# Packed score visits, and attention outputs normalised by rows

### Which function is being tuned?

```python
xn = _layernorm(x)
# attention
Q, K, V = ((xn @ w).reshape(batch, seq, 16, 16) for w in (qw, kw, vw))
Q, K = rope(Q, freq), rope(K, freq)              # then (batch, head, seq, 16)
score = Q @ swapaxes(K, -1, -2) / sqrt(float16(256))
weights = softmax(score - 1e10 * (1 - tril(ones)))
merged = transpose(weights @ V, (0, 2, 1, 3)).reshape(batch, seq, 256)
attn = merged @ ow
# experts
scores = sigmoid(_l2norm(xn) @ _l2norm(gate_w).T)
topk_scores, topk_idx = top_k(scores, 8)
combine = sum(one_hot(topk_idx, 16) * (topk_scores / sum(topk_scores))[..., None], axis=1)
y = einsum('neh,ehd->ned', silu(xn @ w_gate) * (xn @ w_up), w_down)
ffn = einsum('ned,ne->nd', y, combine) + (silu(xn @ sw_gate) * (xn @ sw_up)) @ sw_down
out = x + attn + ffn
```

### What was edited?

The 16 visits of the first pass become 10. Two groups of block 1 share a visit, and so do block 2 of one group and block 0 of the same group; block 3 stays alone. VectorE masks both diagonals of a packed visit in one operation. The visits are spread over the units 2 to 15.

The outputs of the attention stay in the layout in which the products leave them, with four heads of a group on partitions 0 to 15 of each quarter and the denominator on partition 16. The denominators go by DRAM to a tile of 128 partitions, are inverted there, go by DRAM again and are broadcast to all partitions of their head; VectorE multiplies. The upper 16 partitions of each quarter receive a copy of the outputs; ScalarE rounds that copy to 16 bits, and GpSimd subtracts it from the whole, so that one operand carries high and low part. The transposes and the split of the merged rows are gone, and the projection moves from unit 2 to unit 9.

```diff
-MAXES = [(i, g) for i in range(NT) for g in range(NG)]
-FIRST_MAXES = [(i, g) for half in range(2) for i in range(NT) for g in (2 * half, 2 * half + 1)]
-NMAX = len(MAXES)
-ROWS_BY_VECTOR = (1, 2)
-MASKED = [k for k, (i, g) in enumerate(MAXES) if i in ROWS_BY_VECTOR]
+def visit(i, g):
+
+    if i == 1:
+        return [(1, g, 0), (1, g + 1, 2 * P)]
+    if i == 2:
+        return [(2, g, 0), (0, g, 3 * P)]
+    return [(3, g, 0)]
+
+
+VISITS = [visit(1, 0), visit(1, 2)] + [visit(i, g) for i in (2, 3) for g in range(NG)]
+FIRST_VISITS = [v for g in (0, 2) for v in (visit(1, g), visit(2, g), visit(2, g + 1), visit(3, g), visit(3, g + 1))]
+NVIS = len(VISITS)
+ROWS_SEEN_AFTER = {1: 2, 0: 6, 2: 6, 3: NVIS}
+MASKED = [k for k, v in enumerate(VISITS) if len(v) == 2]
+NORM_AT = {(2, 1): [0], (3, 0): [1], (5, 2): [2], (6, 2): [3]}
+UPPER_AT = {(3, 1): [0], (3, 2): [1], (6, 1): [2], (8, 1): [3]}
...
-    slots = [(2, 0), (2, 1), (3, 0)] + [(e, 1) for e in range(3, UNITS - 1)]
-    assert len(slots) == NMAX
-    for part in range(4):
-        gaps[4 + part, 2].append(f"ahead{part}")
-    for k, where in enumerate(slots):
-        gaps[where].append(k)
+    for part, where in enumerate(((3, 2), (6, 2), (8, 1), (8, 2))):
+        gaps[where].append(f"ahead{part}")
+    for k, e in enumerate((2, 4, 5, 7, 9, 10, 12, 13, 14, 15)):
+        gaps[e, 1].append(k)
...
+            def spread_denominators(b, half):
+
+                k = 2 * b + half + 1
+                groups = slice(2 * half, 2 * half + 2)
+                sp.wait_ge(oT_out, NG * b + 2 * half + 2)
+                sp.dma_start(ddram, oT[HD:P:HP, groups, :]).then_inc(den_out, 16)
+                sp.wait_ge(den_out, 16 * k)
+                sp.dma_start(den[:, :], ddram.rearrange("r g (c w) -> (r g c) w", w=HP)).then_inc(den_in, 16)
+                for r in range(4):
+                    sp.dma_start(oT[HP * r + HD:HP * (r + 1), groups, :],
+                                 oT[HP * r:HP * r + HD, groups, :]).then_inc(twice_in, 16)
+
+            def send_reciprocals(b, half):
+
+                k = 2 * b + half + 1
+                sp.wait_ge(rden_done, k)
+                sp.dma_start(rdram.rearrange("r g (c w) -> (r g c) w", w=HP), rden[:, :]).then_inc(recip_out, 16)
+                sp.wait_ge(recip_out, 16 * k)
+                if half == 1:
+                    sp.wait_ge(norm_done, NG * b + 2)
+                for r in range(4):
+                    sp.dma_start(recip[HP * r:HP * (r + 1), :, :], rdram[r].partition_broadcast(HP)).then_inc(recip_in, 16)
...
                 sp.dma_start(cdram[n], cT[:, :]).then_inc(c_out, 16)
                 sp.wait_ge(c_out, 16 * (n + 1))
                 if not first:
+                    spread_denominators(n - 1, 0)
                     turn_qk(n)
+                    send_reciprocals(n - 1, 0)
+                    spread_denominators(n - 1, 1)
+                    send_reciprocals(n - 1, 1)
                 for q in range(4):
                     if not first and q in (1, 3):
-                        for i in (q - 1, q):
+                        for i in ((1,) if q == 1 else (0, 2, 3)):
...
             def body(b, more, ahead):
                 if more:
                     send_c(b + 1, False)
+                else:
+                    for half in range(2):
+                        spread_denominators(b, half)
+                        send_reciprocals(b, half)
...
-            pool.memset(vaug[:, :, :, HD:HD + 1], 1.0)
+            pool.memset(vaug[:, :, :, HD:HD + 1], 1.0 / HS)
...
+            def mix(b, g):
+                pool.wait_ge(upper_done, NG * b + g + 1)
+                pool.tensor_tensor(mixed[:, g, :], oT[:, g, :], upper[:, :], ALU.subtract).then_inc(mix_done, 1)
...
+                    for g in {3: [0], 4: [1], 7: [2], 8: [3]}.get(e, ()):
+                        mix(b, g)
...
             def take_oT(b, g):
                 act.wait_ge(pv_done, NG * b + g + 1)
+                act.wait_ge(mix_done, NG * b)
+                act.activation(oT[:, g, :], OUT[:, g % 2, :], ACT.Copy).then_inc(oT_out, 1)
+
+            def take_upper(b, g):
+                act.wait_ge(norm_done, NG * b + g + 1)
                 if g >= 1:
-                    act.wait_ge(o_full, NG * b + g)
-                act.activation(oT[:, :], OUT[:, g % 2, :], ACT.Copy).then_inc(oT_out, 1)
+                    act.wait_ge(mix_done, NG * b + g)
+                act.activation(upper[:, :], oT[:, g, :], ACT.Copy, scale=upper_lanes[:, 0:1]).then_inc(upper_done, 1)
...
-                        if e == 1 and gap == 0:
-                            act.wait_ge(xres_in, 16 * (b + 1))
-                            for k in range(KD):
-                                act.wait_ge(mT_full, KD * b + k + 1)
-                                act.activation(mhi[:, k, :], aux[:, k, :], ACT.Copy, scale=HS).then_inc(m_hi, 1)
+                        for g in UPPER_AT.get((e, gap), ()):
+                            take_upper(b, g)
...
-                i, g = block_and_group(n, k)
-                diag = max_banks(n, k)[:, :, P * i:P * (i + 1)]
-                dve.wait_ge(s1_full, NMAX * n + k + 1)
-                if mask_by_vector(n, i):
+                seen = max_banks(n, k)
+                halves = seen.rearrange("p r (s c) -> p r s c", s=2)
+                dve.wait_ge(s1_full, NVIS * n + k + 1)
+                if mask_by_vector(n, k):
                     done = len(MASKED) * (n - 1) + MASKED.index(k) + 1
-                    dve.tensor_tensor(diag, diag, below[:, :].unsqueeze(1).to_broadcast([P, 4, P]), ALU.min).then_inc(s1_masked, 1)
+                    diags = (halves[:, :, :, P:2 * P] if parts(n, k)[0][0] == 1
+                             else seen[:, :, 2 * P:4 * P].rearrange("p r (s c) -> p r s c", s=2))
+                    dve.tensor_tensor(diags, diags, below[:, :].unsqueeze(1).unsqueeze(1).to_broadcast([P, 4, 2, P]),
+                                      ALU.min).then_inc(s1_masked, 1)
                     dve.wait_ge(s1_masked, done)
-                dve.tensor_reduce(qkpad[:, i, 4 * g:4 * g + 4, HD], max_banks(n, k)[:, :, 0:P * (i + 1)],
-                                  AX_X, ALU.max).then_inc(max_done, 1)
+                if parts(n, k)[0][0] == 1:
+                    g = parts(n, k)[0][1]
+                    last = dve.tensor_reduce(qkpad[:, 1, 4 * g:4 * g + 8, HD].rearrange("p (s r) -> p r s", s=2), halves,
+                                             AX_X, ALU.max)
+                else:
+                    for i, g, c in parts(n, k):
+                        last = dve.tensor_reduce(qkpad[:, i, 4 * g:4 * g + 4, HD], seen[:, :, c:c + P * (i + 1)],
+                                                 AX_X, ALU.max)
+                last.then_inc(max_done, 1)
...
+            def invert(b, half):
+                dve.wait_ge(den_in, 16 * (2 * b + half + 1))
+                dve.reciprocal(rden[:, :], den[:, :]).then_inc(rden_done, 1)
+
             def normalise(b, g):
-                o = aux[:, 0, :].rearrange("p (c w) -> p c w", w=VW)
-                dve.wait_ge(o_full, NG * b + g + 1)
-                dve.reciprocal(orec[:, :], o[:, :, HD]).then_inc(orec_done, 1)
-                dve.wait_ge(orec_done, NG * b + g + 1)
-                dve.tensor_tensor(merged[:, :, 4 * HD * g:4 * HD * (g + 1)].rearrange("p t (h d) -> p t h d", h=4),
-                                  o[:, :, 0:HD].rearrange("p (t h) d -> p t h d", h=4),
-                                  orec[:, :].rearrange("p (t h) -> p t h", h=4).unsqueeze(3).to_broadcast([P, NT, 4, HD]),
-                                  ALU.mult).then_inc(norm_done, 1)
+                dve.wait_ge(recip_in, 16 * 4 * (2 * b + g // 2 + 1))
+                dve.wait_ge(twice_in, 16 * 4 * (2 * b + g // 2 + 1))
+                dve.tensor_tensor(oT[:, g, :], oT[:, g, :], recip[:, g % 2, :], ALU.mult).then_inc(norm_done, 1)
...
                 for q in range(EARLY, EXPS):
-                    if q >= 16 and q % 8 == 4:
-                        normalise(b, q // 8 - 2)
                     if more:
                         for name in STEP_FILLS[q]:
                             task(b + 1, name)
-                normalise(b, NG - 2)
+                invert(b, 0)
                 for e in range(UNITS):
                     for gap in range(3):
-                        if e == 1 and gap == 0:
-                            for k in range(KD):
-                                dve.wait_ge(m_hi, KD * b + k + 1)
-                                dve.scalar_tensor_tensor(out=mlo[:, k, :], in0=aux[:, k, :], scalar=HS, in1=mhi[:, k, :],
-                                                         op0=ALU.mult, op1=ALU.subtract).then_inc(mT_out, 1)
+                        if (e, gap) == (2, 0):
+                            invert(b, 1)
+                        for g in NORM_AT.get((e, gap), ()):
+                            normalise(b, g)
                         if gap == 1:
```

(130 more changed lines are left out.)

8 lines of the change are left out of this document (5 added, 3 removed).

### Where does the old version spend its time?

How to read it: one execution, slowest core, us unless ns; L and a number is a source line. 1 busy time by engine, 2 the same in 40 slices (tenths; PEclk the granted TensorE clock), 3 DMA queues, 4 the chain that set the end, 5 groups by cost and what they waited for, 6 DMA issues and landing times.

```text
span 815.7 us, 15793 instructions
## 1 busy us (share of the span) xinstructions
PE 734.9 (90%) x5722; PEld 390.4 (48%) x5722; DVE 530.7 (65%) x942; ACT 432.0 (53%) x685; POOL 459.7 (56%) x434
## 2 busy tenths in 40 slices
PE   3462699999999999999999999999999999998997
PEld 1330145553556345553556345553556345552665
DVE  6791448877598648876598657877598656840321
ACT  3773473369333773369433773359433783358432
POOL 4266137764576436764576436764576437663675
PEclk9555599999999799999999799999999799999999
DMA  7603332331312321321312321321412321311000
GB/s 206 202 0 131 103 55 59 117 97 47 90 58 78 102 53 58 116 83 53 97 58 71 109 53 58 116 71 57 105 58 64 103 53 58 116 60 38 1 1 27
DMA packets 78343, 62.87 MB, mean 77 GB/s; under 512 B 55776, under 2 KB 72048, under 8 KB 74224
## 3 DMA queue, kind: packets, MB, share of 16 engines
q1 hardware_dynamic: 78320, 62.59, 26.7%
HBM read 45.27 MB, written 4.46 MB: 61 GB/s over the span
## 4 chain that ended last, share of the span: by engine, by line
PE 67%; DVE 13%; issue 7%; ACT 7%; DMA 3%; POOL 1%; SPq 1%; DVEq 0%; ACTq 0%; POOLq 0%
PE psum L953 16%; PE psum L945 12%; PE psum L937 12%; PE psum L904 8%; DVE qkpad L663 6%; PE psum L890 5%; ACT probs L482 5%; PE psum L861 3%; PE psum L916 2%; DMA qkT<-qkpad 2%; PE psum L826 2%; PE psum L858 2%; PE psum L963 2%; DVE psum L661 2%; DVE xn L591 1%
## 5 line engine op out<-in xcount | busy, mean ns | idle before, releaser
L393 POOL TENSOR_TENSOR act<-act,cbc 128x512 f32<-128x512 f32 x136 | 172.8, 1270 | 174.7 <-DVE act L692 174.7
L497 ACT ACTIVATE act<-psum 128x512 f32<-128x512 f32 x136 | 81.2, 597 | 277.2 <-PE psum L937 277.2
L663 DVE TENSOR_REDUCE qkpad<-psum 128x4 f16<-128x512 f32 (+3 forms) x128 | 190.3, 1494 | 20.4 <-PE psum L861 18.5
L482 ACT ACTIVATE probs<-psum 128x1024 f32<-128x1024 f32 (+3 forms) x256 | 169.4, 707 | 48.5 <-PE psum L890 45.8
L953 PE MATMUL psum<-wd,hhi 128*128 128x256 f16 x1088 | 186.6, 274 | 0.7 <-POOL hlo L397 0.7
L397 POOL TENSOR_TENSOR hlo<-act,hhi 128x512 f16<-128x512 f32 x136 | 157.3, 1157 | 10.5 <-ACT hhi L503 10.5
L384 POOL TENSOR_SCALAR_AFFINE_SELECT probs<-probs 128x512 f32<-128x512 f32 x128 | 86.9, 685 | 125.4 <-ACT probs L482 125.2
L692 DVE SCALAR_TENSOR_TENSOR act<-psum,act 128x512 f32<-128x512 f32 x136 | 93.9, 690 | 90.4 <-PE psum L945 87.9
L953 PE MATMUL psum<-wd,hlo 128*128 128x256 f16 x544 | 148.3, 273 | 0.0
L945 PE MATMUL psum<-xnT,wu 128*128 128x512 f16 x544 | 139.8, 379 | 0.0
L937 PE MATMUL psum<-xnT,wg 128*128 128x512 f16 x544 | 139.8, 379 | 0.0
(11 more groups left out here) (103 smaller groups left out, 649.7 us busy)
## 6 DMA issues: line engine op xcount, KB each, us to landing
cbc<-c_scratch SPq DMA_DIRECT2D x32, 1024.0 KB, 4.9
out_y<-mT SPq DMA_DIRECT2D x16, 256.0 KB, 2.3
xn<-in_L_attn_x SPq DMA_DIRECT2D x8, 256.0 KB, 3.2
cbc<-in_L_ffn_w_down SPq DMA_DIRECT2D x1, 2048.0 KB, 8.9
xres<-in_L_attn_x SPq DMA_DIRECT2D x8, 256.0 KB, 2.9
qkT<-qkpad SPq DMA_TRANSPOSE x56, 3.3
xnT_next<-xn SPq DMA_TRANSPOSE x28, 2.4
c_scratch<-cT SPq DMA_DIRECT2D x8, 32.0 KB, 1.6
```

What stands on the lines that cost most here:

```text
L393: pool.tensor_tensor(a, a, cbc[:, e, :], ALU.mult).then_inc(h_done, 1)
L482: act.activation(probs[:, g % 2, 2 * pr:2 * pr + 2, POFF[j]:POFF[j] + n], ps[:, 2 * pr:2 * pr + 2, 0:n], ACT.Exp, scale=1.0 / 16.0).then_i ...
L663: dve.tensor_reduce(qkpad[:, i, 4 * g:4 * g + 4, HD], max_banks(n, k)[:, :, 0:P * (i + 1)], AX_X, ALU.max).then_inc(max_done, 1)
```

### What were the times without the change?

| | |
|---|---|
| device time, median of 3 runs | 816.5 us (806.22 to 819.2) |
| the profiled execution, its time | 817.83 us |
| the profiled execution, its span | 815.7 us |
| busy share: TensorE, VectorE, ScalarE, GpSimd | 90%, 65%, 53%, 56% |
| the chain that ended last, by engine | PE 67%, DVE 13%, issue 7%, ACT 7%, DMA 3% |
| gate of unit 0 and up of unit 3, in the image whose units begin there | start at 297.94 and 308.81 us |
| chain of waits, one unit: gate, up, down | 0.86, 0.86, 1.42 us |
| chain of waits, transposes of outputs (L916) | 0.59, 0.59, 0.59, 0.44 us |
| chain of waits, transposes of merged rows (L926), projection (L963) | 0.87 and 1.82 us |
| store of 32 KB in DRAM (`c_scratch<-cT`), issue to landing | 1.6 us |

### What happened to the run time?

The edit cost 12.8% of the run time.

The changed kernel takes 915.13 us in the median of 4 runs (913.52 to 920.36), beside 813.88 us for the kernel before in the same comparison: a ratio of 1.128, 95% interval 1.119 to 1.137. Its profiled execution took 920.36 us, 5 us above that median, with a span of 918.5 us; that of the kernel before took 817.83 us, 4 us above its median. Differences of less than 1 us an image between two traces therefore show little.

What follows compares the result with a forecast made beforehand. TensorE, with 67% of the chain of waits, was taken to bound the kernel. For each of seven images -4.1 us for products, +4.5 for the wait and +2 for VectorE gave +2.4, some +17 us: 834 us, range 806 to 854.

Steps and rivals of the forecast that it cites:

- The sum: For each of seven images: -4.1 us for products, +4.5 for the wait, +2 for VectorE, so +2.4, some +17 us.
- Products taken off TensorE: 16 output transposes, 8 merged-row transposes and about 1 us of mask products and visits leave TensorE: -4.1 us an image.
- VectorE waits in unit 2 for the second load of denominators: Small transfers queue behind SyncE's transposing loads until some 307; up of unit 3 starts near 308.5, not 304: +4.5 us.
- Packing gives VectorE 4.4 us against 3.6 of TensorE in neighbouring units: Packed visits and normalisations in units 4, 5 and 9, 10: 2 to 4 us of stall where 0.8 stood; +2 summed.
- The other side: Hops quick or slack enough that neither wait reaches TensorE; 4.1 us saved seven times: 788 us; faster by over 2%: 0.14.

### Why the prediction missed

The prediction said 834 us, range 806 to 854, slower being the likeliest; the changed kernel took 915.13 us, 12.8% longer than the kernel before. The direction held. The sum was short by a whole second chain of waits, the first wait was too small, and the products taken off were worth less than was put down.

**The main cause** is where the new work stands in the programs of the engines, not the work itself. With inversion, normalisation, upper copies, differences and projection moved to later units, and every transfer kept, the same kernel took 824.6 us, so the places alone cost some 90 of the 101 us. In the middle images two causes share them about equally: engines that stand at the chain of copy, difference and projection, and VectorE that stands at the second inversion. Moving only the copies, differences and projection brought 869.43 us (6.1 us less for each of six middle images), and moving inversion and normalisations as well, with the chain two units later again, brought the other 6.4 us ((592.79 - 554.68) / 6). The last image, which has no score visits, took 79.25 us before, 89.91 us after and 77.56 us with the late places; there the chain is nearly all of it, as VectorE stood only 1.59 us at the second inversion.

**Products taken off TensorE, -4.1 us an image, "nearly all of it on the path": about half of it, and given back elsewhere.** The products are gone (16 and 8 transposes, 16 of 32 mask products), but no run became faster than the kernel before, not even with the late places and the old visits (814.84 us, ratio 1.010, 1.006 to 1.015). Where VectorE has room a gain shows: the last image took 77.56 us with the late places and packed visits, 79.25 before, though its granted clock was lower (0.93, 0.98). In a middle image of the run with late places and old visits (181.76 to 272.61 us), beside one of the kernel before with the same granted clock of 1.00 up to unit 0 (364.09 to 454.34), VectorE's product of unit 0 comes 25.2 us after the addition instead of 26.4, and that of unit 2 another 4.0 us later instead of 6.6, of which 1.8 is the projection that stood there. So the 24 transposes, 3.1 of the 4.1 us, were worth about 2.0 us. From unit 2 to unit 16 the same images take 53.7 and 49.4 us, and only 1.8 us of the difference are the projection. The rest lies in units with new work on VectorE and ScalarE (5.34 us from unit 6 to unit 7 instead of 3.8); VectorE's four multiplications, which took 0.68 us each in the changed kernel and 1.07 in the mean of this run, moved there from the attention part. That they use up the gain is argued from the trace and was not tested by itself.

**VectorE waits in unit 2 for the second load of denominators, +4.5 us: the mechanism was right, the size too small.** The transposing loads took 5.43 us of issuing in the changed kernel and the rest followed in the forecast order. VectorE stood 6.84 us, and 8.34 us passed between the products of unit 1 and unit 2. With the transfers of denominators, reciprocals and upper halves and both inversions left out, so that the outputs are not normalised, the kernel took 875.0 us, 5.2 us less for each middle image; with the other chain out of the way, moving this wait gave 6.4. What was off most is when TensorE would be ready: 34 us after VectorE's addition for the image ahead was the estimate (304 less 270.01), and 30.2 was measured (gate of unit 3 ended at 327.83, the addition began at 297.68). The load came sooner too, 34.6 us after the addition instead of 37. The image read for the forecast was one of the longer ones of that kernel, 94.08 us, its product of unit 0 starting 30.2 us after the addition at a granted clock of 0.83; the next one took 90.25 us, with 26.4 at 1.00. Up of unit 3 started 36.1 us after the addition, earlier than forecast (38.5), and yet TensorE stood 5.99 us.

**The chain of ScalarE's copy, GpSimd's difference and the projection: missing from the sum, and the step that failed.** The prediction named SyncE and VectorE only. In unit 3 ScalarE's second upper copy stands ahead of the silu of unit 4 and waits for GpSimd's first difference, which stands behind two operations of GpSimd, the first of which waits for VectorE's product of unit 3: 6.32 us of ScalarE idle, 5.65 us from product to product. In unit 9 the projection stands ahead of up and waits for the fourth difference: 3.08 us of TensorE idle, and the granted clock of the next 4 us was 0.57, so that its 16 products took 3.45 us and not 1.92. From unit 8 to unit 9 so pass 9.04 us where the kernel before, without the projection there, has 3.0 to 3.4. With the copies, differences and projection alone moved later these steps were 1.8 to 2.6 us and 5.3 us, and the kernel took 869.43 us. These waits are new and none is a transfer. The Trainium skill (PSUM — Partial Sum Buffer, Engine vs sequencer instructions) says that the queues of ScalarE, VectorE and GpSimd are strict first in, first out; the trace agrees: the silu of unit 4 ran at 342.71, right behind the copy that had waited, though its gate was ready some 3 us before.

**Packing gives VectorE 4.4 us against 3.6 of TensorE in neighbouring units, 2 to 4 us of stall an image: right in kind.** The kernel before with packed visits alone took 827.69 us, ratio 1.022 (1.013 to 1.031), 15 us in all; by the traces 1.3 us are lost in each of six middle images, with the mask products saved already in it, and the rest is in part the granted clock of one execution. A unit with a mask of 1.22 us, maxima of 1.76 + 0.69 and the product of 0.69 is 4.36 us of VectorE. TensorE's 3.6 us were a unit's 3.14 and some 0.4 for the visit, for which the forecast had no row; the 8 products of a visit took 0.40 us. Its share of the 101 us is small.

**The other side, 788 us with neither wait reaching TensorE:** with the late places the second inversion no longer waits in unit 2 and the projection waits for nothing, and the time was 824.6 us. Both the gain of the products and VectorE's room in the units with visits had been taken too high.

### What carries over to other kernels?

When work moves to another engine, walk through the program of every engine that the new work touches, also those that only pass it on, and ask at each new wait which ready work stands behind it; a buffer that only one holder can use at a time (here the upper copy) ties two engines' programs together like a wait for data. Put such work in each program as late as its last reader allows: here five kinds of work placed later were worth 90 us, with every transfer kept. An image without the disputed work, as the last one here without visits, is a free experiment in the trace.

### What did the runs show of the hardware?

A wait on TensorE costs twice: in the stretch of 4 us after one with 1.00 us of work the granted clock was 0.57, and each product of the projection took 421 ns in the median of the changed kernel, 273 ns in the kernel with late places, where it waits for nothing. A store to DRAM and the issue of the load that depends on it are 2.05 and 2.38 us apart for 16 KB each, so from the first transposing load (318.97) to the arrival of the second denominators (332.27) 13.3 us pass in one program of SyncE, though hardly any data move. The kernel before takes 94.08 and 90.25 us for its images in turn, with the same program. The first 8 us or so after the addition differ, in the granted clock (the third number from the end of each row):

```profile
272.00:280.00 8.00, 8.00 (x66) 2.04 (x58) 2.79 (x20) 5.58 (x11) 2.00 (x4) 0.58 0.42 131
...
366.00:374.00 8.00, 7.94 (x82) 2.40 (x74) 4.07 (x22) 7.78 (x15) 2.64 (x4) 1.00 0.41 131
```

Whoever reads one image only may take the longer one for the rule, as the forecast did.

SyncE needs 3.75 us to issue the eight small loads of the output weights that replace one of 0.47 us, ahead of the first expert weights. Nothing of it is left in the first image: VectorE's product of unit 0 starts 114.46 us into the changed kernel, 115.71 us into the kernel before.
